# Routing experts per pair of row tiles inside graph layer two, with four full expert tiles worked on before the other nine are chosen

**Profiler page.** The page is one execution under the profiler, slowest core; times in us unless marked ns, Lnnn a source line. Parts: engine busy times, 40 slices in busy tenths (PEclk is TensorE's granted clock), DMA queues, the critical chain, the costliest instruction groups (busy, mean ns, idle before and its releaser), DMA issues. The chain is left out here.

```text
span 1013.3 us, 11196 instructions
## 1 busy us (share of the span) xinstructions
PE 953.7 (94%) x4330; PEld 671.4 (66%) x4331; DVE 521.2 (51%) x822; ACT 210.9 (21%) x349; POOL 66.9 (7%) x111
## 2 busy tenths in 40 slices
PE   7999999999799999999999999999999995699995
PEld 7565666765465587787877555778778783565553
DVE  2779765652677866334341565464846615222222
ACT  4110222221353442131300002203113000122220
POOL 1110000000000000000000100000000000222311
PEclk9999999999899999999999999999999998599999
DMA  9974300000402124000000594741302213724330
GB/s 284 348 228 93 2 1 1 1 1 28 170 24 89 54 87 154 1 32 19 12 32 16 193 349 170 239 150 45 93 16 77 62 31 122 280 91 125 122 96 30
DMA packets 42880, 100.54 MB, mean 99 GB/s; under 512 B 8004, under 2 KB 18745, under 8 KB 42576
## 3 DMA queue, kind: packets, MB, share of 16 engines
q1 hardware_dynamic: 31360, 63.25, 20.2%
q0 software_dynamic: 4688, 20.87, 6.2%
q10 hardware_dynamic: 6784, 15.75, 4.4%
HBM read 76.59 MB, written 30.15 MB: 105 GB/s over the span
## 5 line engine op out<-in xcount | busy, mean ns | idle before, releaser
L144 PE MATMUL ps<-mem 128*125 128x384 f32 (+1 forms) x960 | 326.3, 492 | 4.6 <-ACT mem L1165 1.8
L144 PEld LDWEIGHTS ps<-mem 128*125 128x125 f32 x960 | 176.1, 188 | 123.2 <-issue 9.8
L954 PE MATMUL ps<-mem 125*128 125x250 f32 x1200 | 255.4, 374 | 2.0 <-DVE mem L1356 1.1
L954 PEld LDWEIGHTS ps<-mem 125*128 125x128 f32 x1200 | 227.2, 189 | 30.7 <-DVE mem L1356 1.7
L972 PE MATMUL ps<-mem 128*125 128x384 f32 x480 | 157.3, 486 | 0.7 <-ACT mem L1161 0.7
L972 PEld LDWEIGHTS ps<-mem 128*125 128x125 f32 x480 | 88.8, 187 | 63.5 <-ACT mem L1161 1.0
L899 DVE SCALAR_TENSOR_TENSOR mem<-mem 125x2500 f32<-125x2500 f32 x10 | 27.6, 2762 | 99.7 <-PE ps L954 99.2
L879 ACT ACTIVATE mem<-mem,es 125x250 f32<-125x250 f32 x100 | 42.8, 493 | 129.0 <-issue 41.6
L1784 PE MATMUL ps<-mem 128*128 x156 | 52.1, 490 | 1.3 <-ACT mem L1637 0.7
L1765 PE MATMUL ps<-mem 128*128 x156 | 51.6, 485 | 0.6 <-issue 0.6
L456 DVE TENSOR_TENSOR mem<-mem 128x2560 f16<-128x2560 f16 (+1 forms) x50 | 50.9, 1077 | 0.0
(11 more groups left out here) (208 smaller groups left out, 786.3 us busy)
## 6 DMA issues: line engine op xcount, KB each, us to landing
mem<-L_ffn_W SPq DMA_DIRECT2D x8, 1152.0 KB, 10.7
mem<-L_gnn_W SPq DMA_DIRECT2D x3, 2304.0 KB, 21.1
x_d<-mem ACTq DMA_DIRECT2D x10, 384.0 KB, 2.3
xa_d<-mem ACTq DMA_DIRECT2D x10, 384.0 KB, 5.1
mem<-x_d POOLq DMA_DIRECT2D x5, 768.0 KB, 10.4
mem<-xa_d SPq DMA_DIRECT2D x10, 384.0 KB, 4.1
mT_d<-mem SPq DMA_DIRECT2D x10, 375.0 KB, 2.7
mem<-mT_d SPq DMA_DIRECT2D x10, 375.0 KB, 6.8
```

The source lines that it names most:

```text
L144: last = nc.tensor.matmul(ps[:R, bank + a, 0:HALF + a * more], lhs[:, k, :], w[:, k, a * HALF:(a + 1) * HALF + a * more], start=(k == 0), ...
L954: last = nc.tensor.matmul(ps[:, n, k % 2 * 2 * R:(k % 2 + 1) * 2 * R], x_all[:R, j, k * P:(k + 1) * P], att[:R, j, :], start=(j == 0), sto ...
```

**Old kernel.**

| what | value |
|---|---|
| time, median of 3 runs | 1018.39 us (1016.67 to 1018.75) |
| profiled execution: its own time | 1015.01 us |
| profiled execution: span | 1013.3 us |
| mean granted TensorE clock, share of full | 0.978 |
| TensorE matmul busy (PE) | 953.7 us, 94% |
| TensorE weight load busy (PEld) | 671.4 us, 66% |
| VectorE busy (DVE) | 521.2 us, 51% |
| ScalarE busy (ACT) | 210.9 us, 21% |
| GpSimd busy (POOL) | 66.9 us, 7% |

**Computes.**

```python
edge_index = jnp.stack([src, dst])
xn = _layernorm(x, axis=-1)
x = x + _L0_gnn_ref(xn, ...) + _L0_mix_ref(xn[None], ...)[0]
x = x + _L0_ffn_ref(_layernorm(x, axis=-1)[None], ...)[0]
...
def _L0_ffn_ref(x, Wg, bg, W1, b1, W2, b2):      # 768 -> 384 -> 768, 4 experts
    gate_logits = jnp.einsum('bte,en->btn', x, Wg) + bg
    top = jnp.argmax(gate_logits, axis=-1)
    h = jax.nn.gelu(jnp.einsum('bte,neh->nbth', x, W1) + b1[:, None, None, :], approximate=False)
    y = jnp.einsum('nbth,nhe->nbte', h, W2) + b2[:, None, None, :]
    onehot = jax.nn.one_hot(top, N_EXP, dtype=x.dtype)
    out = jnp.einsum('nbte,btn->bte', y, onehot)
    return out
```

**Modification.** Layer two's loop and the expert block become one block.

- While layer two runs, VectorE picks the experts of a pair of row tiles, TensorE ranks these rows within their experts with `tri` and the running counts in `seen`, and VectorE and TensorE add their node numbers to a table `nodes` of 4 experts x 10 tiles.
- During the last pair, the four row-tile pairs already finished (1000 rows) are counted; the full 128-row tiles in them are numbered and four of them are chosen (`choose_full`). Their rows are gathered while layer two's last product runs, and the first tile is transposed inside that product.
- The last pair's gate logits, ranks and places are worked out between the steps of the first expert tiles; then the other nine tiles are chosen (`choose_rest`).
- The expert stage has no hardware loops. It works tile by tile: the up product of the next tile stands ahead of the down product of this one. `fb2_row` is added to the gathered row of `x1` ahead of the down product, so that one add follows it.
- The second expert weights `F2_l` are loaded when the last aggregation has ended, and one GELU is run ahead of the stage.

```diff
+        FULL = 4
+        REST = EXPERT_TILES - FULL
...
+                sp.wait_ge(g2.att_ready, B + 1)
+                sp.dma_start(fb2_row, fb2.rearrange("(o e) d -> o (e d)", o=1).to_broadcast([P, NEXP * D])).then_inc(f2ld, 16)
+                sp.wait_ge(g2.y_mm, 3 * B)
+                for e in range(NEXP):
+                    sp.dma_start(F2_l[:, :, e * D:(e + 1) * D], F2[e].rearrange("(k p) f -> p k f", p=P)).then_inc(f2ld, 16)
...
+                for t in range(2 * FULL):
+                    rstd_last(t)
+                for u in range(2):
+                    pool.wait_ge(xl_st[u], 32 * FULL)
+                    pool.wait_ge(x1_st[u], 32 * FULL)
+                pool.wait_ge(read_rd, 1)
+                gather_x(0)
+                gather_x(1)
+                rstd_last(T - 2)
+                gather_x1(0)
+                gather_x(2)
+                gather_x(3)
+                rstd_last(T - 1)
+                gather_x1(1)
+                for s in range(EXPERT_TILES):
+                    scatter(s)
+                    if s + 2 < EXPERT_TILES:
...
+                        gather_x1(s + 2)
+                    if s + 4 < EXPERT_TILES:
...
+                        gather_x(s + 4)
...
+                keep_xlT(0)
+                keep_xlT(1)
+                store_x1(B - 1, 1)
+                store_xl(B - 1, 1)
+                gelu(0)
+                for s in range(EXPERT_TILES):
+                    keep_hT(s)
+                    if s + 1 < EXPERT_TILES:
+                        gelu(s + 1)
+                    if s + 2 < EXPERT_TILES:
+                        keep_xlT(s + 2)
...
+                def choose_full():
+                    step(nc.vector.tensor_scalar(full_f, full_f, MAGIC, MAGIC, ALU.add, ALU.subtract))
+                    prefix(before, full_f)
...
+                    look_up(slot_no[:, 0:FULL], code.rearrange("p e t -> p (e t)"), FULL, node_of[:, 0:FULL])
+                    nc.vector.tensor_scalar(to_read[:, 0:FULL], node_of[:, 0:FULL], -1.0, 0.0, ALU.add, ALU.max).then_inc(read_rd, 1)
...
+                g2.z_dve(dve, 0)
+                for b in range(B):
+                    if b + 1 < B:
+                        g2.score_dve(dve, b + 1)
+                    if b:
+                        place(b - 1, 3)
+                    if b + 1 < B:
+                        g2.att_dve(dve, b + 1)
+                    else:
+                        add_nodes(b - 1, 3)
+                        count_full(3)
+                    g2.invert_dve(dve, b)
+                    if b + 1 < B:
+                        g2.z_dve(dve, b + 1)
+                    else:
+                        choose_full()
+                    g2.product_there(dve, b, 0)
+                    finish_rows(b, 0)
+                    gate_logits(b, 0)
+                    if 0 < b < B - 1:
+                        add_nodes(b - 1, 3)
+                    g2.product_there(dve, b, 1)
+                    finish_rows(b, 1)
+                    if b + 1 < B:
+                        gate_logits(b, 1)
+                        pick_experts(b)
+                first_who = expert_now(0)
+                add_up_bias(0, first_who)
+                gate_logits(B - 1, 1)
+                pick_experts(B - 1)
+                second_who = expert_now(1)
+                add_up_bias(1, second_who)
+                add_x1_bias(0, first_who)
+                add_down(0)
+                place(B - 1, 7)
+                who = expert_now(2)
+                add_up_bias(2, who)
+                add_nodes(B - 1, 7)
+                choose_rest(7)
+                add_x1_bias(1, second_who)
+                add_down(1)
+                for s in range(2, EXPERT_TILES):
+                    now = who
+                    if s + 1 < EXPERT_TILES:
+                        who = expert_now(s + 1)
+                        add_up_bias(s + 1, who)
+                    add_x1_bias(s, now)
+                    add_down(s)
...
+                for b in range(B):
+                    final = b + 1 == B
+                    pe.wait_ge(g2.att_ready, b + 2)
+                    for n in range(3):
+                        g2.aggregate_pe(pe, b, n)
+                        if n == 1 and b:
+                            pe.wait_ge(g2.z_rd, b)
+                            if b >= 2:
+                                pe.wait_ge(n_rd, b - 1)
+                            rank(b - 1, 3)
+                    if b:
+                        pe.wait_ge(rk_rd, b)
+                    if final:
+                        place_nodes(b - 1, 3, True)
+                        pe.wait_ge(n_rd, b + 1)
+                    g2.sum_z_pe(pe, b)
+                    if b == 0:
+                        pe.wait_ge(w2ld, 16)
+                    for a in range(2):
+                        g2.product_pe(pe, W2_s, b, 0, a)
+                    if 0 < b and not final:
+                        pe.wait_ge(g2.z_rd, b + 1)
+                        place_nodes(b - 1, 3, False)
+                    g2.product_pe(pe, W2_s, b, 1, 0)
+                    if final:
+                        turn_rows_of(0)
+                    g2.product_pe(pe, W2_s, b, 1, 1)
+                turn_rows_of(1)
+                who = expert_now(0)
+                up(0, who)
+                for s in range(EXPERT_TILES):
+                    now = who
+                    if s + 1 < EXPERT_TILES:
+                        who = expert_now(s + 1)
+                        up(s + 1, who)
+                    turn_hidden(s)
+                    if s == 1:
+                        pe.wait_ge(rk_rd, B)
+                        place_nodes(B - 1, 7, True)
+                    if s + 2 < EXPERT_TILES:
+                        turn_rows_of(s + 2)
+                    down(s, now)
+                    if s == 0:
+                        pe.wait_ge(g2.o_rd, 2 * B)
+                        rank(B - 1, 7)
```

The new TensorE functions for the routing are these:

```diff
+                def rank(b, bank):
+                    pe.wait_ge(rt_oh, 2 * b + 2)
+                    nc.tensor.matmul(ps[:R, bank, 8:16], tri, oh[:R].rearrange("p t e -> p (t e)"), start=True, stop=False)
+                    nc.tensor.matmul(ps[:R, bank, 8:16], ones[:R, :R], seen[:R, 2 * b:2 * b + 2, :].rearrange("p t e -> p (t e)"),
+                                     start=False, stop=True).then_inc(rk_mm, 1)
+
+                def place_nodes(b, bank, counted):
+                    pe.wait_ge(at_rd, 3 * b + 3)
...
+                        last = nc.tensor.matmul(ps[:, bank, 16:16 + NK], at_lane[:R, u, :], at_slot[:R, u].rearrange("p e t -> p (e t)"),
+                                                start=(u == 0), stop=(u == 1))
+                    if counted:
+                        last = nc.tensor.matmul(ps[:, bank, 56:56 + NEXP], ones[:R, :], seen[:R, 2 * b + 2, :], start=True, stop=True)
+                    last.then_inc(n_mm, 1)
```

More of the change, by code:

```diff
@@ L911, in first_score_dve @@
                 self.score_dve(dve, 0)
[L913 to L974, removed]
@@ new lines, in invert_dve, with product_there, keep_y_act @@
+            def invert_dve(self, dve, b):
+                dve.wait_ge(self.z_mm, b + 1)
+                if b:
+                    dve.wait_ge(self.o_rd, 2 * b)
+                nc.vector.reciprocal(rz[:R], ps[:R, 3, 0:2]).then_inc(self.z_rd, 1)
+            def product_there(self, dve, b, u):
+                dve.wait_ge(self.o_mm, b * 2 + (u + 1))
+                if u == 0:
+                    dve.wait_ge(self.z_rd, b + 1)
+            def keep_y_act(self, act, b):
+                for n in range(3):
+                    act.wait_ge(self.y_mm, b * 3 + (n + 1))
+                    if n == 0 and b:
+                        act.wait_ge(self.o_mm, b * 2)
+                    nc.scalar.activation(yb[:, 2 * n:2 * n + 2, :].rearrange("p k n -> p (k n)"), ps[:, n, 0:4 * R], ACT.Copy).then_inc(self.y_rd, 1)
@@ new lines, in aggregate_pe, with sum_z_pe @@
+            def aggregate_pe(self, pe, b, n):
+                if b:
+                    pe.wait_ge(self.y_rd, (b - 1) * 3 + (n + 1))
+                for k in range(2 * n, 2 * n + 2):
+                    for j in range(T):
+                        last = nc.tensor.matmul(ps[:, n, k % 2 * 2 * R:(k % 2 + 1) * 2 * R], x_all[:R, j, k * P:(k + 1) * P], att[:R, j, :],
+                                                start=(j == 0), stop=(j == T - 1))
+                last.then_inc(self.y_mm, 1)
+            def sum_z_pe(self, pe, b):
+                pe.wait_ge(self.z_sum, b + 1)
+                if b:
+                    pe.wait_ge(self.z_rd, b)
+                for u in range(2):
+                    last = nc.tensor.matmul(ps[:R, 3, u:u + 1], z_part[:R, u * R:(u + 1) * R], ones[:R, 0:1], start=True, stop=True)
+                last.then_inc(self.z_mm, 1)
@@ new lines, in product_pe @@
+            def product_pe(self, pe, w, b, u, a):
+                if b and a == 0:
+                    pe.wait_ge(self.o_rd, (b - 1) * 2 + (u + 1))
+                for k in range(K):
```

(205 more changed lines are left out.)

316 lines of the change are left out of this document (123 added, 193 removed).

**Estimate beforehand.** TensorE was taken to set the end where the change acts. Savings of 34.6 + 2.5 less costs of 6, 1, 1.5 and 1.5 gave 27 us, so 1018.4 - 27 = 991 us, range 983 to 1001.

**Outcome.** Run time went down by 3.7%.

The changed kernel takes 979.68 us (median of 4 runs, 977.97 to 981.14) beside 1017.53 us before (median of 4 runs, 1013.87 to 1018.75). The ratio is 0.9632 with a 95% interval of 0.9615 to 0.9649, so it is faster by some 38 us.

A forecast was written before the change was run, and what follows sets the result against it.

The forecast's parts named there:

- The main cause: Between layer two's last product and the first expert product: 36.6 us without expert product shrink to about 2, 34.6 saved.
- With the expert pace unchanged: Expert stage: a pair of expert tiles was taken to keep its 18.45 us, so no gain was counted.
- The small matmuls for routing: TensorE's stream: eight to ten small matmuls per pair of row tiles cost about 1.2 us, 6 for five pairs.
- The handshake for the counts: Before layer two's last products: waiting for the counts costs about 1.5 us.
- the late choice of nine tiles: Expert stage: late gathers or the choice of the nine tiles cost about 1.5 us.
- one tile's transposes inside the last product: Layer two: one more tile's transposes there cost 1 us.
- Start-up of the expert stage: After layer two's last product: one tile's transposes and a start-up remain, about 2 us together.
- The tail: Kernel's end: a tile ahead leaves only the copy open, about 1.5 us saved; one add less saves 1 more.
- The rival for a slower kernel: Expert stage: tile-by-tile work opens 2.5 us per tile, 33 us for 13, about 1024 us; chance of slower 0.03.
- VectorE's small steps: Layer two: they fit where VectorE waits 11.8 us per pair for the aggregation, so cost nothing there.

**Why the prediction was right on the direction and too small on the gain.**

**The main cause was named.** Before the change, TensorE did no expert product from 846.63 to 883.23 us. Of these 36.6 us, VectorE needed 8.7 to finish and gate the last pair's rows, routing and placing of all rows took 19.7 up to the first gather at 875.07, and gather, transposes and copies 8.2. In the timeline before these borders are the last gate logits, the first gather and the two sets of row transposes:

```profile
855.16 0.16 DVE L1405 TENSOR_TENSOR logits<-lg,bg_row 125x4 f32<-125x4 f32 x1
...
875.07 1.08 POOL L1592 DMA_INDIRECT mem<-xl_d,mem  x1 [18.88 <-DVE mem L1701]
...
879.20 1.54 PE L1756 MATMUL ps<-ident,mem 128*128 128x128 f32 x6 [4.63 <-DMA mem<-xl_d,mem]
...
881.10 1.54 PE L1756 MATMUL ps<-ident,mem 128*128 128x128 f32 x6 [0.36 <-DMA mem<-xl_d,mem]
```

After the change 0.5 us are left, a gain of 36.1 us out of 37.1 between the spans. The forecast had 36.6 shrink to 2. With all thirteen tiles chosen ahead of the first, and the routing still per pair, 29.1 us stand open and the kernel takes 1008.11 us for 979.68. So the overlap of four expert tiles with the last pair's routing is what pays; routing per pair alone took 7.5 us off that stretch there and made layer two 4.4 us longer.

**TensorE's clock belongs to the same stretch.** The windows of both kernels over it, before and then after (length, busy time of TensorE's matmuls, of its weight loads, of VectorE, ScalarE and GpSimd, then granted clock, DMA share and GB/s):

```profile
847.00:883.00 36.00, 16.16 (x72) 15.16 (x72) 13.46 (x47) 1.13 (x2) 6.27 (x12) 0.57 0.68 242
```

```profile
846.00:883.00 37.00, 35.80 (x139) 22.47 (x139) 25.18 (x76) 6.65 (x12) 8.63 (x10) 1.00 0.45 147
```

Before, TensorE worked 16 of 36 us at a mean granted clock of 0.57, near the lower level of 1.2 GHz, and six row transposes took 1.54 us; after, the clock stays at 1.00, 2.4 GHz, and they take 0.82. The Trainium skill, "TensorE: Matmul & The Clock Gate", section "What's actually happening", says that the array is throttled to half by default and that activity releases it. The trace agrees: 0.57 where TensorE worked 16.16 of 36 us, 1.00 where it worked 35.80 of 37.

**The step that failed: costs set too high and a pace held unchanged.** By name:

- "With the expert pace unchanged": it did not stay. Two tiles take 17.99 us for 18.45, which is 108.0 us over twelve tiles for the 110.6 from the first up product to the last before, a gain of 2.6 us that the sum did not hold and for whose absence the forecast gave no reason. With the loops of the kernel before written out and nothing else changed, a pair takes 18.18 us: over half of the difference goes with the hardware loops; the rest is put down to the order, which no run changed alone. The wait for GELU in the pair before, shown below, could have been read: TensorE idled 0.41 us a pair ahead of the second tile's hidden transposes.
- The small matmuls for routing were put at 1.2 us per pair of row tiles, 6 in all. A middle pair of layer two became 0.88 us longer (42.17 for 41.29) with eight of them, and all five pairs together cost about 4.9: the 5.1 by which layer two grew, less the 0.48 and 0.66 of the next point, and 0.95 in the expert stage. Four of them cost 0.44 us, near the 0.49 reckoned, but a middle pair holds eight where the 1.2 us stood for ten, and the first pass of layer two holds none.
- The handshake for the counts was put at 1.5 us and took 0.48; the late choice of nine tiles was put at 1.5 and took 1.18; one tile's transposes inside the last product were put at 1 and took 0.66.
- Start-up of the expert stage was put at 2 us and took 0.5, since the first tile is transposed and copied during the last product.

The pair before, from the second tile's hidden transposes to the down products:

```profile
948.65 0.55 PE L1773 MATMUL ps<-ident,mem 128*128 128x128 f32 x3 [0.41 <-ACT mem L1630]
949.32 8.00 PE L1784 MATMUL ps<-mem 128*128 x24
```

These terms come to 2.6 + 1.1 + 1.0 + 0.3 + 0.3 + 1.5 = 6.8 us. The tail was nearly as forecast: the end is 0.7 us shorter, and the last tile takes 9.2 us for 10.7, where 9.2 is what the expert stage's 119.4 us leave beside twelve tiles, the wait of 1.18 and the small matmuls; that is 2.2 for 2.5. So the forecast gain of 27 becomes 27 + 6.8 - 0.3 = 33.5 us; with the 3.5 of the next paragraph it is the 37.1 between the spans, to 0.1.

**What is not the change's.** Layer two starts 3.5 us earlier in the trace after. The work up to there is the same in both. In the six traces of this study that start lies at 636.5, 638.9, 638.9, 638.9, 640.0 and 640.5 us, in no order of kernels with or without the change. Most of the difference arises from 266 to 276 us, here before and then after:

```profile
266.00:276.00 10.00, 9.23 (x41) 6.18 (x42) 4.64 (x8) 4.04 (x9) 0.00 (x0) 0.71 0.03 12
```

```profile
266.00:276.00 10.00, 8.67 (x55) 5.79 (x54) 7.25 (x12) 4.43 (x9) 0.00 (x0) 1.00 0.11 40
```

The granted clock there is 1.00 after and 0.71 before; in the four other kernels it is 0.71 to 0.83, though three of them do this work as the changed kernel does, and layer two starts latest in the two traces at 0.71. Just ahead of it TensorE waited 2.34 us for VectorE in the trace after and 4.01 in the five others. So these 3.5 us between the two profiles are taken as chance and not as the change's; that is read from six traces and not tested by itself. The medians lie 37.9 us apart, and how much of that is such chance stays open.

**The rival for a slower kernel was real, but its condition did not hold.** It said that working tile by tile might lay open the chain of bias, GELU and hidden transposes of every tile, at 2.5 us each and 1024 us in all. With the up product of the next tile moved behind the down product, so that no tile is ahead, the kernel takes 1030.72 us in one run, and eight tiles in a row take 11.6 us each, 2.6 more than in the changed kernel. In the changed kernel the tile ahead covers the chain, and a tile takes 9.0 us.

**VectorE's small steps cost nothing in layer two, as forecast.** A middle pair grew only by the small matmuls. Nor did the order of loads fail: the second weights are asked for at 830.4 us, the last of the four loads lands 18.8 us after its issue, and the first down product starts at 857.63, so some 7 us were in hand. Asked for 20 us later, at the end of the last product, they hold TensorE up for 10.23 us and the kernel takes 992.86 us in one run.

**What to carry to other kernels.**

Where a stage waits until all of its input has been sorted, look for a part whose place is certain before the last input is there, and work on it while the rest is sorted; here four full tiles cover some 29 us of VectorE steps, gathers and transposes, while spreading the sorting alone over the earlier stage took 7.5 us off the open stretch and cost 4.4 in that stage. Such an overlap holds only if the loads that it needs are moved up as well, and if a tile stays ahead to cover the chain between the engines. When small matmuls are put between long ones, price them by the delay of the long ones, and price the pace of the stage behind them anew when its loops or order change.

**What the runs showed of the hardware.**

- A wait of 1.4 us in every tile cost more than its length. In the kernel without a tile ahead the mean granted clock was 0.95 from 900 to 1000 us, where no longer wait stands, and some down products took 5.8 us where others took 4.13, so a tile took 11.6 us for 9.0; a single wait of 1.18 us in the changed kernel left the clock at 1.00 from 846 to 883 us.
- Written out, the hardware loops of the expert stage made a pair of tiles 0.27 us shorter (18.45 to 18.18 us), and none of it lay at the loop's turn: from the down products to the next up products it was 7.84 us with the loops and without. 0.20 us lay between the second tile's hidden transposes and the down products.
- Four loads of 1152 KB took 12.8 us at most to land when they began ahead of the gathers in the kernel before, 18.8 us in the changed kernel and 17.9 us when asked for after layer two's last product, with gathers and stores beside them both times. The Trainium skill, "DMA: Bandwidth & Descriptors", section "Issuing engines are not separate DMA queues", says that transfers started by different engines share the same DMA engines and interleave; the landing times agree.
